# A fixed row region per expert, second-layer weights quantized inside the routed groups, and the shared steps split around the groups

**Profile.** One profiled execution on the slowest core, in us unless ns is written; L12 is line 12 of the kernel. 1 busy time (PEld: TensorE's weight loads), 2 busy tenths in 40 slices (PEclk: granted clock), 3 DMA queues, 4 the chain that ended last, 5 costly groups with the idle time before them and its releaser, 6 DMA issues.

```text
span 1057.4 us, 16246 instructions
## 1 busy us (share of the span) xinstructions
PE 867.8 (82%) x6120; PEld 608.0 (57%) x6127; DVE 671.9 (64%) x1287; ACT 516.6 (49%) x665; POOL 206.9 (20%) x216
## 2 busy tenths in 40 slices
PE   5887999999999999999999999999991315534652
PEld 4434777876576576677667887777780313511211
DVE  6267458535656656756766566667533976857973
ACT  4522422234544545565556554555613995435651
POOL 5000010470011011011111111010111001456554
PEclk8899999999999999999999999999996555556665
DMA  9994005348666657667676787787455361023127
GB/s 334 341 367 175 1 1 181 143 185 277 214 187 205 216 152 221 221 187 219 199 241 204 223 250 237 229 258 218 124 197 157 129 248 55 1 114 126 41 88 190
DMA packets 136509, 194.41 MB, mean 184 GB/s; under 512 B 10108, under 2 KB 86012, under 8 KB 136173
## 3 DMA queue, kind: packets, MB, share of 16 engines
q1 hardware_dynamic: 119830, 154.76, 44.0%
q0 software_dynamic: 11184, 30.09, 10.6%
q10 hardware_dynamic: 5415, 8.49, 2.4%
HBM read 145.63 MB, written 47.69 MB: 183 GB/s over the span
## 4 chain that ended last, share of the span: by engine, by line
PE 57%; DVE 18%; ACT 9%; issue 8%; DMA 4%; POOL 4%; SPq 0%; ACTq 0%; DVEq 0%; POOLq 0%
PE ps L1903 30%; PE ps L1913 16%; ACT wbuf L838 4%; DVE hbuf L1289 2%; PE ps L1825 2%; PE ps L1924 2%; POOL xg_rows L693 2%; ACT area L818 1%; PE ps L1893 1%; DVE wbuf L1309 1%; DMA area<-og_rows,back 1%; DMA acc_rows<-xbs,slot 1%; PE ps L1797 1%; POOL area L717 1%; DVE bst L1041 1%
## 5 line engine op out<-in xcount | busy, mean ns | idle before, releaser
L1903 PE MATMUL ps<-area,wbuf 128*128 128x256 f16 (+11 forms) x3840 | 437.5, 275 | 1.4 <-ACT area L818 1.1
L1903 PEld LDWEIGHTS ps<-area,wbuf 128*128 128x128 f16 x3840 | 372.6, 98 | 58.8 <-issue 3.4
L1309 DVE SCALAR_TENSOR_TENSOR wbuf<-area,wbuf 128x2048 f16<-128x2048 f32 x96 | 217.2, 2290 | 109.6 <-ACT wbuf L838 109.6
L1913 PE MATMUL ps<-wbuf,area 128*128 128x512 f16 (+5 forms) x960 | 212.5, 379 | 2.8 <-DVE area L1298 2.6
L838 ACT ACTIVATE wbuf<-area 128x2048 f16<-128x2048 f32 x96 | 179.9, 1905 | 1.0 <-issue 1.0
L638 POOL DMA_INDIRECT acc_rows<-xbs,slot x40 | 63.0, 1574 | 496.6 <-DVE xbs L1344 340.7
L1913 PEld LDWEIGHTS ps<-wbuf,area 128*128 128x128 f16 (+5 forms) x960 | 98.0, 104 | 107.9 <-DVE area L1298 6.5
L1289 DVE SCALAR_TENSOR_TENSOR hbuf<-ps,sil 128x512 f32<-128x512 f32 (+11 forms) x112 | 60.4, 540 | 62.7 <-PE ps L1903 62.4
L799 ACT ACTIVATE sil<-ps 128x512 f32<-128x512 f32 (+11 forms) x112 | 53.0, 473 | 82.6 <-PE ps L1903 82.5
L806 ACT CAST area<-hbuf 128x512 f16<-128x512 f32 (+5 forms) x48 | 28.6, 595 | 123.0 <-DVE hbuf L1289 123.0
L809 ACT CAST area<-hbuf 128x304 f16<-128x304 f32 (+5 forms) x64 | 27.6, 431 | 99.0 <-DVE hbuf L1289 99.0
(11 more groups left out here) (356 smaller groups left out, 969.6 us busy)
## 6 DMA issues: line engine op xcount, KB each, us to landing
area<-_L_ffn_gate_up_proj_dram SPq DMA_DIRECT2D x128, 512.0 KB, 4.6
area<-in_L_ffn_down_proj_dram SPq DMA_DIRECT2D x32, 1024.0 KB, 7.0
xs_rows<-area SPq DMA_DIRECT2D x1, 17192.5 KB, 50.8
area<-in_L_ffn_Wg_dram SPq DMA_DIRECT2D x8, 1024.0 KB, 5.8
xbs<-xs_rows ACTq DMA_DIRECT2D x22, 264.5 KB, 4.7
area<-in_L_ffn_Wd_dram SPq DMA_DIRECT2D x8, 512.0 KB, 6.7
acc_rows<-rtb POOLq DMA_DIRECT2D x1, 2304.0 KB, 14.8
wbuf<-in_x_dram SPq DMA_DIRECT2D x4, 512.0 KB, 6.0
```

The source lines that it names most:

```text
L1309: dve.scalar_tensor_tensor(out=wbuf[:, at, 1, c * CH:(c + 1) * CH], in0=stage[:, n % NSTG, :], scalar=WSCALE, in1=wbuf[:, at, 0, c * CH:(c ...
L1903: last = pe.matmul(to[:, j * n:(j + 1) * n], wbuf[:, par, wh, n0:n0 + P], xT(at, n)[:, xh * CC + k, :], start=first, stop=(k == CC - 1 and ...
L1913: last = pe.matmul(to[0:m, :], hT(n)[:, kk, hh, b0:b0 + m], wbuf[:, par, wh, n0:n0 + C], start=(kk == 0 and hh == 0 and wh == 0), stop=(kk ...
```

**Old kernel.**

| what | value |
| --- | --- |
| median of three runs | 1066.62 us (1060.07 to 1067.98) |
| the profiled execution: its own time, its span | 1059.57 us, 1057.4 us |
| TensorE busy, whole span | 867.8 us, 82% |
| VectorE, ScalarE, GpSimd busy | 671.9, 516.6, 206.9 us |
| 160 to 765 us: TensorE busy, VectorE, ScalarE | 601.98, 383.71, 306.66 of 605 us |
| 160 to 765 us: granted clock, DMA share, bytes moved | 1.00, 0.67, 209 GB/s |
| 765 to 850 us: TensorE, VectorE, ScalarE busy, granted clock | 41.49, 50.11, 45.23 of 85 us, 0.72 |
| 850 to 1058 us: the same | 93.27, 147.88, 107.55 of 208 us, 0.59 |
| ScalarE on one weight set of block 1: rounding (two parts), sign | 2.09 + 1.22, 2.85 us |

**Computes.**

```python
# block 0, mixing: channel norm, attention over 256 places, 512x512 map with relu
# block 0, feed-forward: top 4 of 16 experts, inner width 1024, and a shared expert
gu = jnp.einsum('th,ehi->eti', x, gate_up_proj)
gate, up = jnp.split(gu, 2, axis=-1)
h = jax.nn.silu(gate) * up
expert_out = jnp.einsum('eti,eih->eth', h, down_proj)
routed = jnp.einsum('te,eth->th', aff, expert_out)
sh = jax.nn.silu(x @ shared_gate_w) * (x @ shared_up_w)
shared = sh @ shared_down_w
# block 1, mixing: per-channel mean, max and deviation, their median, a sigmoid gate
# block 1, feed-forward: top 2 of 8 experts (128 rows each) and a shared expert, with
def _weight_quant(w):
    s = 1.0 / jnp.clip(jnp.mean(jnp.abs(w)), 1e-05)
    return jnp.clip(jnp.round(w * s), -1.0, 1.0) / s
def _bitlinear(x, w, nw):
    xn = _rmsnorm(x, nw, BIT_EPS)
    xq = _ste(_act_quant(xn), xn)
    wq = _ste(_weight_quant(w), w)
    return xq @ wq
```

**Patch.** Two of the four shared steps (tokens 0 to 511) stay in front of the routed groups, and two (tokens 512 to 1023) come behind them, with the shared weights loaded and split a second time; the high and low rows of the late tokens are kept in HBM meanwhile. Each expert has a fixed region of 1024 rows in the scattered rows, so a row's place is its expert times 1024 plus its number in that expert, and the work that fitted packed regions falls away; the whole routing up to the scatter's indices moves into the first shared step. The weight buffer is a ring of eight pieces in place of two sets of six. The nine weight sets of block 1 are loaded, summed (now on VectorE), rounded and signed (on ScalarE) during routed groups 7 to 16, one set per group, stored to HBM as bfloat16, and read back behind the groups. The accumulator is read and added, and half of the statistics are taken, inside the last shared step.

The core of the diff:

```diff
-    NSW = T // SWIN
+    NEARLY, NLATE = 2, 2
+    assert NEARLY + NLATE == T // SWIN
...
+    wide = [SWIN] * NEARLY + list(SIZES) + [SWIN] * NLATE
+    R0, R1 = NEARLY, NEARLY + E0
...
+        ring = wbuf[:, 0:NRING * CH].bitcast(F16).rearrange("p (s h n) -> p s h n", s=NRING, h=2)
+        xreg = wbuf[:, NRING * CH:(NRING + 4) * CH]
...
+        def slot_free(w, c):
+            g, was = divmod(NPC * group(w) + c - NRING, NPC)
+            v = R0 - 1 if g == 0 else R0 + g - 1
+            return (s_gu, 2 * (unit0[v] + (was + 1) * per_piece[v])) if was < 4 else (s_down, block0[v + 1])
+        def layer1_of(w):
+            return w - R0 - 6 if 0 <= w - R0 - 6 <= E1 else None
...
+            def load_layer1(m):
+                if m >= 2:
+                    sp.wait_ge(s_wq, m - 1)
+                else:
+                    sp.wait_ge(s_ord, 2)
+                g, d = (sWg, sWd) if m == 0 else (Wg[m - 1], Wd[m - 1])
+                sp.dma_start(lraw[m % 2][:, 0:CC * C].rearrange("p (k n) -> p k n", k=CC),
+                             g.rearrange("(k p) n -> p k n", p=P)).then_inc(s_lw[m % 2], 16)
+                sp.dma_start(lraw[m % 2][:, CC * C:LW].rearrange("p (k n) -> p k n", n=C),
+                             d.rearrange("(k p) n -> p k n", p=P)).then_inc(s_lw[m % 2], 16)
+            def store_quantized(m):
+                sp.wait_ge(s_wq, m + 1)
+                sp.dma_start(wq_dram[m * P:(m + 1) * P, :], lout).then_inc(s_wst, 16)
...
+                    if c == 3 and layer1_of(w - 3) is not None:
+                        store_quantized(layer1_of(w - 3))
+                    if c == 3 and layer1_of(w - 1) is not None:
+                        load_layer1(layer1_of(w - 1))
...
+            def weight_round(m):
+                act.wait_ge(s_sw, m + 1)
+                act.activation(lraw[m % 2][:, 0:CC * C], lraw[m % 2][:, 0:CC * C], ACT.Identity, bias=magic[:, :],
+                               scale=sw[:, m, 0:1]).then_inc(s_mag, 1)
+                act.activation(lraw[m % 2][:, CC * C:LW], lraw[m % 2][:, CC * C:LW], ACT.Identity, bias=magic[:, :],
+                               scale=sw[:, m, 1:2]).then_inc(s_mag, 1)
+            def weight_sign(m):
+                act.wait_ge(s_mag, 2 * (m + 1))
+                if m >= 1:
+                    act.wait_ge(s_wst, 16 * m)
+                act.activation(lout, lraw[m % 2], ACT.Sign, bias=nmagic[:, :]).then_inc(s_wq, 1)
...
-                    if NSW <= w + 1 < NWIN:
+                    if R0 <= w + 1 <= R1:
                         convert(w + 1, q)
-                if w + 1 == NSW:
-                    for b in range(len(blocks[NSW])):
-                        rows_in(NSW, b)
-                if NSW < w + 2 < NWIN:
-                    for b in range(len(blocks[w + 2])):
-                        load_rows(w + 2, b)
-                if NSW <= w + 1 < NWIN:
+                    if layer1_of(w - 1) is not None and q == 1:
+                        weight_round(layer1_of(w - 1))
+                    if layer1_of(w - 1) is not None and q == 2:
+                        weight_sign(layer1_of(w - 1))
+                if w + 1 == R0:
+                    for b in range(len(blocks[R0])):
+                        rows_in(R0, b)
+                load_after(w + 2)
...
-            weight_sum(0)
-            weight_sum(1)
-            for m in range(E1):
-                weight_round(m)
-                if m + 2 < E1 + 1:
-                    weight_sum(m + 2)
-                weight_sign(m)
...
-            def route_rows_of():
-                link(dve.tensor_tensor(work, here.unsqueeze(1).to_broadcast([P, 3, E0, E0]),
-                                       rtab[:, :, :].unsqueeze(2).to_broadcast([P, 3, E0, E0]), ALU.mult))
-                for j, out_e in enumerate((wide_e, base_e, over_row)):
-                    ins = dve.tensor_reduce(out_e, work[:, j], AXX, ALU.add)
-                link(ins)
-                link(dve.tensor_tensor(over_row, over_row, base_e, ALU.subtract))
-                link(dve.tensor_tensor(oh, pos, wide_e.unsqueeze(1).to_broadcast([P, TT, E0]), ALU.is_ge))
-                link(dve.tensor_tensor(oh, oh, over_row.unsqueeze(1).to_broadcast([P, TT, E0]), ALU.mult))
-                link(dve.tensor_tensor(pos, pos, base_e.unsqueeze(1).to_broadcast([P, TT, E0]), ALU.add))
-                link(dve.tensor_tensor(pos, pos, oh, ALU.add))
...
             def routing_0(at):
                 if at == 0:
                     route_softmax()
+                    route_more()
                 elif at == 1:
-                    route_more()
+                    route_same()
                 elif at == 2:
-                    route_same()
-                elif at == 3:
                     route_mask()
+                elif at == 4:
+                    route_counts()
+                    route_places()
+                    route_slots(range(K0))
+                    route_rows()
+                    route_done()
+                    route_order()
             def routing_1(at):
                 if at == 0:
-                    route_counts()
-                    route_places()
-                elif at == 1:
-                    route_order()
-                elif at == 2:
                     route_over()
-                elif at == 3:
-                    route_rows_of()
-                elif at == 4:
-                    route_slots(range(K0))
-                    route_rows()
                     route_tables()
-                    route_done()
+                    dve.sem_inc(s_ord, 1)
             def nothing(at):
                 pass
+            def sums(i0, i1):
+                for j, (a0, a1) in enumerate(SUMS):
+                    if i0 == a0:
+                        dve.wait_ge(s_acc[j], ACC0[j] + 16)
+                dve.tensor_tensor(res[:, i0:i1, :], res[:, i0:i1, :], gring[:, i0:i1, :], ALU.add).then_inc(s_comb, 1)
+            def late_sums(at):
+                if at == 3:
+                    sums(0, 2)
+                    dve.wait_ge(s_comb, 1)
+                    stats(0, res[:, 0, :])
+                    stats(1, res[:, 1, :])
+                elif at == 4:
+                    sums(2, 4)
+                    sums(4, 8)
+                    dve.wait_ge(s_comb, 3)
+                    for i in range(2, NEARLY * SWIN // P):
...
+            def weight_sum(m):
+                dve.wait_ge(s_lw[m % 2], 32 * (m // 2 + 1))
+                dve.tensor_reduce(asum[:, m, 0:1], lraw[m % 2][:, 0:CC * C], AXX, ALU.add, apply_absolute_value=True)\
+                    .then_inc(s_abs, 1)
+                dve.tensor_reduce(asum[:, m, 1:2], lraw[m % 2][:, CC * C:LW], AXX, ALU.add, apply_absolute_value=True)\
+                    .then_inc(s_abs, 1)
+            def layer1_weights(w):
+                def at_quarter(at):
+                    if at == 0 and layer1_of(w - 1) is not None:
+                        weight_scale(layer1_of(w - 1))
+                    if at == 3 and layer1_of(w) is not None:
+                        weight_sum(layer1_of(w))
+                return at_quarter
...
+            window(R1, late_sums if NLATE == 1 else nothing)
+            for w in range(R1 + 1, NWIN):
+                window(w, late_sums)
             dve.sem_inc(s_over, 1)
-            for i in range(TT):
-                for j, (i0, _) in enumerate(SUMS):
-                    if i == i0:
-                        dve.wait_ge(s_stage[j], chunk_landed(NPC * (E0 + 1) - 1 - (NPC * (E0 + 1) - 1 - j) % NSTG) + 16)
-                dve.tensor_tensor(res[:, i, :], res[:, i, :], gring[:, i, :], ALU.add).then_inc(s_comb, 1)
-                dve.wait_ge(s_comb, i + 1)
+            dve.wait_ge(s_shd, TT)
+            for i in range(NEARLY * SWIN // P, TT):
                 stats(i, res[:, i, :])
-                if i == 3:
-                    weight_scale(0)
-            weight_scale(1)
             norm_scale(1e-6)
             for i in range(TT):
                 dve.tensor_scalar(v1[:, i, :], res[:, i, :], agg[:, i, 0:1], rs[:, 0, i:i + 1], ALU.subtract, ALU.mult)\
-                    .then_inc(s_v, 1)
-            weight_scale(2)
...
+            def router_work(at):
                 if at == 0:
                     last_logits()
-            def router_count(at):
-                if at == 0:
+                elif at == 3:
                     count_places()
             def nothing(at):
                 pass
...
+            for w in range(R1, NWIN):
+                window(w, nothing)
```

More of the change, by code:

```diff
@@ L215, in metaformer_kernel @@
-        junk = wf[:, o:o + 3 * C]
+        lraw = [xreg[:, j * LW:(j + 1) * LW] for j in range(2)]
+        lout = xreg[:, 2 * LW:2 * LW + LW // 2].bitcast(BF16)
+        v1 = wbuf[:, 4 * CH:4 * CH + TT * C].rearrange("p (t c) -> p t c", t=TT)
+        LX = 5
+        wq_x = xreg[:, 0:LX * LW // 2].bitcast(BF16).rearrange("p (m n) -> p m n", m=LX)
```

(117 more changed lines are left out.)

543 lines of the change are left out of this document (270 added, 273 removed).

**Forecast.** TensorE was taken to bound the kernel from the first shared step to the last routed group, VectorE chains behind that. The terms 24 + 2 + 27 - 22 - 7 = +24 led to 1089 us, range 1063 to 1110.

**Outcome.** Slower: a run takes 3.4% more time than it did.

| | before | after |
| --- | --- | --- |
| median of four runs each | 1063.34 us (1057.77 to 1067.98) | 1099.14 us (1097.69 to 1101.6) |
| ratio after to before | | 1.0341 (1.0279 to 1.0403) |
| span of the profiled execution | 1057.4 us | 1095.8 us |
| first routed group starts | 250.75, behind four shared steps | 212.69, behind two |
| last routed result written | 797.43 | 795.81 |

The account below looks back on a forecast made before the run.

Parts of the forecast that it names:

- Front: Before the first routed group: with two shared steps, about 24 us of idle TensorE plus some 2 us for a lower clock.
- Groups, from the start of the first to the last routed result: Routed groups: ScalarE's added rounding and sign make each of nine groups 3 us later, 27 us; VectorE's sums fit.
- Between the last routed result and the next normalization: Tail: of 29.5 us of scatter, read-back and sums, only some 7 us of statistics remain behind two shared steps: minus 22.
- Behind that: Routing of layer two: without quantization it loses about 7 us of weight scales and ScalarE work.
- The forecast way to the other side: ScalarE's work in idle time, routing ten microseconds earlier: front costs 14, groups nothing, about 1052 us; faster by over 1% 0.13.

**Why the prediction held, and where its terms were off.**

The kernel was predicted to become slower, 1089 us with a range of 1063 to 1110, and it took 1099.14 us, a ratio of 1.034 (1.028 to 1.040) to the kernel before. The main cause is where the change puts its work, in two places: the quantization on ScalarE stands ahead of silus for which TensorE ends up waiting, and two shared steps in front are too short for the routing and the scatter. With the same quantization moved behind the silus, into gaps in which ScalarE waits for VectorE anyway, the kernel took 1074.4 us; with three shared steps in front and one behind it took 1076.7 us; with both, 1054.9 us, 0.995 of the kernel before.

- **Front: predicted 24 us of idle TensorE and 2 us of lower clock; measured 26.8 us to the start of the first group, and 2.1 us more for its first products.** The mechanism was the forecast one: the scatter of the token rows ends too late for two shared steps. The routing was put at 155 us and ended at 154.3; the first group was put at 211 and started at 212.7. Two parts of that came out by luck. The 10.2 us put between the end of the scatter and the first group were read off the kernel before, where TensorE had the rows after 4.9 us and was held by its fourth shared step; in the change the rows take 4.8 us, and transposes that nothing hides any more another 5.6, 10.4 in all. TensorE was to be free at 187 and was done with the second step at 197.5, since that step and the first hold waits which the prediction did not list (3.05 us for the routing's mask, and 1.02, 1.22 and 3.84 us) and slow products behind them; they fall into the time that the scatter needs anyway, and the wait for the rows alone is 9.61 us. The scatter was put at its 45.8 us of before and took 47.7, but this is no fixed length: with three shared steps in front, where no conversion of the first expert's weights runs beside it, it took 41.6 us. With the third front step the wait for the rows was gone, and the kernel took 22.5 us less.
- **Groups, from the start of the first to the last routed result: predicted 27 us, measured 36.4 us, or 34.3 without the first group's 2.1; this term was too small.** The mechanism was the forecast one: the rounding and the sign on ScalarE were to make TensorE wait 3 us in each of nine groups, and 2.3 to 3.6 us came, 22.8 us more waits than before over all sixteen groups. What the term left out is what the waits do to TensorE's clock. Behind a wait of 3.16 us the granted clock was 0.69 over the next 9.54 us, a mixture of full speed (2.4 GHz) and half (1.2 GHz), and thirty products took 9.54 us there in place of 6.65. In four groups that cost 7.3 us and in the group of the first weight set 1.7 us; the first group's 96 products, behind the wait for the scatter, took 2.1 us more than before, which is the lower clock that the prediction put into the front. Some 2.5 us of the 36.4 are not divided here. When the quantization on ScalarE was cut to a few columns, or moved into the gaps, the slow stretches in the eight groups behind that of the first weight set vanished with the waits.
- **What the prediction did not have to separate, the runs did.** The added weight traffic raised the DMA share of a group from 0.77 to 0.86, but with most of that traffic left out the kernel took 1101.1 us, the same as with it. VectorE's sums of the weights and the ring of eight pieces stayed in the run with ScalarE's part cut, and it took 1072.5 us. So neither traffic, ring nor sums make the loss by themselves.
- **Between the last routed result and the next normalization: predicted -22 us, measured -22.3 us.** The last additions, their read-back and the sums hide behind the late steps; 6.2 us of statistics behind the last shared result were left where 7 were expected. With a single late step in place of two the stretch hides as well: in the kernel with both placements altered it takes 5.4 us beyond its one shared step.
- **Behind that: predicted -7 us, measured -2.6 us; this term was too large.** The prediction took 7 us off for VectorE's weight scales and for ScalarE's work. The scales that VectorE no longer has to work out there were 3.2 us; but ScalarE's work had hardly held up the sigmoid (VectorE waited 0.32 us for it, and waits 0.25 now), and one cost came back. GpSimd's five multiplications of rows by their norm weights used to wait for the end of the quantization and met VectorE's routing comparisons, three of which took 1.65 us each; now they start earlier and meet VectorE's normalization, whose eight operations take 8.48 us in place of 3.74. The comparisons fall to 0.69 us each. The balance of the two is 1.9 us lost.

The sum of the predicted terms was +24, of the measured ones +38.4 us in the profiled executions (35.8 between the medians); of the 14 us between, 7 come from the groups, 3 from the front and 4 from the last part. Even with both placements altered the change gains only half a per cent: the first group still starts 7.2 us late for its three steps, and the groups still take 10.4 us more than before, against some 26 us gained behind them. The forecast way to the other side, ScalarE's work falling into its idle time, did not happen as the change was written, but it was real: it is what the move behind the silus made of it.

**What to carry to other kernels.**

An engine that is busy two thirds of a group can still have no room for 6 us more, if its instructions run in order and the next one that others wait for stands behind the new work. Look in the timeline for the operation behind which the engine itself waits, and put the added work there: the same 6.2 us per group cost about 25 us more behind the conversions than behind the silus, where waits of 3.4 us more than before were left in all groups together. When work that hides a chain is taken from the front to hide another one at the end, compare the length of each chain with the number of steps left: here one step behind was enough, and two in front were not. The length of a chain is itself open to what runs beside it: the scatter took 41.6 to 47.7 us.

**What the runs showed of the hardware.**

Waits of 2.6 to 3.6 us were sometimes followed by a stretch at half clock and sometimes not: thirty products took 6.65 us behind a wait of 2.62 us at 580.25, and 8.11 us behind one of the same length at 647.88, with a granted clock of 1.00 and of 0.81. With the weight traffic cut, the same four groups were slow, by the same times to 0.01 us; with three steps in front, one of the four was another. What decides which of them is slow stays open. In the eight groups, 22.4 us of such waits brought 7.3 us of slow products with them.

VectorE and GpSimd lengthened each other's work in three places, and which of the two lost more differed. At the scatter it was GpSimd. After the change:

```profile
174.05 2.29 DVE L1381 SCALAR_TENSOR_TENSOR wbuf<-area,wbuf 128x2048 f16<-128x2048 f32 x1 [2.03 <-ACT wbuf L927]
174.54 2.64 POOL L707 DMA_INDIRECT xs_rows<-xbs,dest  x1 [0.30 <-issue]
```

Of GpSimd's 32 scatters 28 take 0.97 to 1.36 us. The four that start while VectorE works out the low part of a weight piece (2.29 us each time) take 2.53 to 2.64, and each ends 0.84 to 0.85 us after that operation. Before, three met such an operation; with three steps in front none did, and none took more than 1.37 us. That is most of the difference between 47.7, 45.8 and 41.6 us, and some 6 us of the front's loss may lie in it; no run moved these operations alone.

Beside GpSimd's products of rows VectorE lost more. First the kernel before, then the changed one, in the timeline of both engines:

```profile
909.45 3.74 DVE L1589 TENSOR_SCALAR wbuf<-res,agg,rs 128x512 f32<-128x512 f32 x8
...
915.32 7.04 POOL L673 TENSOR_TENSOR area<-wbuf,area 128x512 f32<-128x512 f32 x5 [10.36 <-ACT wbuf L938]
...
917.92 1.65 DVE L1615 TENSOR_TENSOR wbuf<-wbuf 128x512 f32<-128x512 f32 x1
```

```profile
947.27 8.48 DVE L1710 TENSOR_SCALAR wbuf<-res,agg,rs 128x512 f32<-128x512 f32 x8
...
947.97 7.05 POOL L750 TENSOR_TENSOR area<-wbuf,area 128x512 f32<-128x512 f32 x5 [4.74 <-DVE wbuf L1710]
...
959.86 0.69 DVE L1736 TENSOR_TENSOR wbuf<-wbuf 128x512 f32<-128x512 f32 x1
```

Both kinds of VectorE operation become two to three times as long beside the five products: the comparison 1.65 against 0.69 us, the eight scalings 8.48 against 3.74. GpSimd lost less: the first of its five products, beside small operations of VectorE, took 1.26 us in the kernel before, one beside the comparisons 1.71, and one beside the scalings after the change 1.43. Not every overlap costs: VectorE's statistics of rows kept their 0.69 us beside GpSimd's additions (892 to 905 us before), which kept their 1.27. The Trainium skill, "SBUF — State Buffer", "Who interferes with whom", says that a VectorE instruction with two SBUF inputs contends with a GpSimd instruction that reads SBUF, and that one in a two-port mode contends with GpSimd too, where the one that issues first holds the shared pair of ports for the whole instruction. The trace agrees for the comparisons, which have two SBUF inputs (1.65 against 0.69 us); whether the scalings run in a two-port mode no run here shows.
